# A fourth bank for scores and a new order of three engines in a graph attention kernel

**Trace summary.** One profiled execution on the slowest core, in us unless ns is written; L12 is line 12 of the kernel. 1 busy time (PEld: TensorE's weight loads), 2 busy tenths in 40 slices (PEclk: granted clock), 3 DMA queues, 4 the chain that ended last, 5 costly groups with the idle time before them and its releaser, 6 DMA issues.

```text
span 144.9 us, 3446 instructions
## 1 busy us (share of the span) xinstructions
PE 138.0 (95%) x983; PEld 124.4 (86%) x983; DVE 133.5 (92%) x457; ACT 132.1 (91%) x285; POOL 91.8 (63%) x157
## 2 busy tenths in 40 slices
PE   6998999999999999999999999999999999999950
PEld 5466998999999899999999999999999999989950
DVE  5579999999999999999999999999999989989983
ACT  4659999999999999999999999999999999899951
POOL 2102422781959779595959688695959589760971
PEclk9999999999999999999999999999999999999997
DMA  3999999398999797899979897999695202211025
GB/s 78 304 355 171 327 135 323 70 323 155 348 203 283 176 304 107 291 219 253 239 231 273 245 265 225 271 239 346 231 257 186 72 0 74 69 33 46 7 72 145
DMA packets 52928, 28.80 MB, mean 199 GB/s; under 512 B 28329, under 2 KB 44718, under 8 KB 52910
## 3 DMA queue, kind: packets, MB, share of 16 engines
q1 hardware_dynamic: 52618, 28.45, 73.9%
q10 hardware_dynamic: 292, 0.13, 0.3%
HBM read 24.38 MB, written 4.19 MB: 197 GB/s over the span
## 4 chain that ended last, share of the span: by engine, by line
PE 90%; DVE 3%; ACT 2%; DMA 2%; issue 1%; SPq 1%; POOL 0%; DVEq 0%
PE o_ps L511 37%; PE pT_ps L498 18%; PE ring L487 10%; PE ring L488 10%; PE ring L489 10%; PE ring L483 2%; DMA x_sb<-in_x_dram 2%; ACT near_sb L641 1%; PE ring L511 1%; DVE y_sb L923 1%; PE xT_ps L467 1%; ACT p_sb L648 0%; PE pT_ps L453 0%; DVE mean_var L935 0%; PE pT_ps L458 0%
## 5 line engine op out<-in xcount | busy, mean ns | idle before, releaser
L511 PE MATMUL o_ps<-x_sb,pT_sb 128*128 128x128 f32 x480 | 58.7, 275 | 0.0
L511 PEld LDWEIGHTS o_ps<-x_sb,pT_sb 128*128 128x128 f32 x480 | 57.3, 192 | 1.3
L648 ACT ACTIVATE p_sb<-e_sb,low_all 128x512 f32<-128x512 f32 x64 | 46.1, 724 | 0.0
L870 DVE CUSTOM_DVE_ANT_0 e_sb<-ring,near_sb 128x512 f32<-128x512 f32 x63 | 42.6, 679 | 1.2
L859 DVE SCALAR_TENSOR_TENSOR near_sb<-adj_sb,ring 128x512 f32<-128x512 int32 x57 | 38.6, 677 | 4.2 <-PE ring L483 1.4
L656 ACT COPY pT_sb<-pT_ps 128x512 f32<-128x512 f32 x62 | 36.2, 588 | 2.4 <-PE pT_ps L498 2.1
L641 ACT ACTIVATE ring<-ring,c_lift 128x512 f32<-128x512 f32 x57 | 37.0, 664 | 1.0 <-DVE near_sb L859 0.5
L498 PE MATMUL pT_ps<-ident,p_sb 128*128 128x128 f32 x248 | 36.8, 272 | 0.0
L498 PEld LDWEIGHTS pT_ps<-ident,p_sb 128*128 128x128 f32 x248 | 29.9, 142 | 4.7 <-ACT p_sb L648 0.6
L374 POOL TENSOR_TENSOR halves<-xT_rooted,halves 128x512 fp32r<-128x512 f32 x13 | 16.6, 1274 | 24.5 <-ACT halves L629 24.5
L487 PE MATMUL ring<-halves 128*128 128x512 f32 x60 | 27.5, 458 | 0.5 <-DVE low_all L870 0.5
(11 more groups left out here) (106 smaller groups left out, 113.9 us busy)
## 6 DMA issues: line engine op xcount, KB each, us to landing
adj_sb<-in_adj_dram SPq DMA_DIRECT2D x15, 1024.0 KB, 6.9
x_sb<-in_x_dram SPq DMA_DIRECT2D x15, 256.0 KB, 6.4
out_dram<-y_sb SPq DMA_DIRECT2D x15, 256.0 KB, 5.1
x_blk<-in_x_dram SPq DMA_DIRECT2D x52, 64.0 KB, 5.4
adj_sb<-in_adj_dram SPq DMA_DIRECT2D x4, 256.0 KB, 4.2
x_sb<-in_x_dram SPq DMA_DIRECT2D x2, 128.0 KB, 2.2
out_dram<-y_sb ACTq DMA_DIRECT2D x1, 128.0 KB, 1.9
out_dram<-y_sb SPq DMA_DIRECT2D x1, 128.0 KB, 1.9
```

The lines of the kernel that those rows point to most:

```text
L511: last = nc.tensor.matmul(to, pT_sb[b % 2][:, c, t, :], x_sb[b % XBUF][:, c, :], start=(c == 0), stop=(c == NT - 1))
L648: nc.scalar.activation(p_sb[k][:, t, :, :].rearrange("p c q -> p (c q)"), e_sb[k][:, t, :], ACT.Exp, bias=low_all[:, at:at + 1], scale=-1. ...
L870: nc.vector.tensor_tensor_reduce(out=e_sb[k][:, t, :], in0=score_bank(b, t), in1=near_sb[at % NEARBUF][:], scale=-SLOPE * BIG, scalar=3.0e ...
```

**Timings so far.**

| | us |
|---|---|
| median of 3 runs (lowest, highest) | 146.55 (146.52, 146.56) |
| profiled execution: its own time / its span in the trace | 146.65 / 144.9 |
| TensorE matmuls busy | 138.0 (95%) |
| VectorE busy | 133.5 (92%) |
| ScalarE busy | 132.1 (91%) |
| GpSimd busy | 91.8 (63%) |
| chain that ended last: share of TensorE | 90% |

**Computes.**

```python
# x: (16, 512, 128) f32, adj: (16, 512, 512) int32 with entries 0 or 1
def gnn(hidden, adj, A_interval, a_rel, t_rel, time_w):      # A_interval is adj
    e_struct = jnp.einsum('bid,bjd,rd->bijr', hidden, hidden, a_rel)
    tenc = jnp.cos(A_interval[..., None] * time_w)
    e_time = jnp.einsum('bijt,rt->bijr', tenc, t_rel)
    e = leaky_relu(e_struct + e_time, 0.2)
    idx = jnp.clip(adj - 1, 0, 4)[..., None]
    sel = jnp.take_along_axis(e, idx, axis=-1)[..., 0]
    alpha = jnp.where((adj >= 1) & (adj <= 5), sel, -9e15)
    alpha = softmax(alpha, axis=-1)
    return jnp.einsum('bij,bjd->bid', alpha, hidden)
out = layernorm(x + gnn(x, adj, adj, a_rel, t_rel, time_w), axis=-1, eps=1e-5)
```

**Patch.** From the fourth batch on (b = 3) tile t of every batch has a bank of its own for its scores: the three of the ring, and for t = 3 the bank `xT_ps`. A score then waits for the `add_up` of the same tile a batch before. TensorE's loop has one score, one transposition, three scores, one transposition, one weighing, two transpositions, three weighings. The loops of ScalarE and VectorE have the same operations in another order.

```diff
--- before.py
+++ after.py
@@ -27,6 +27,8 @@
     BLOCKBUF = 3
     HALFBUF = 3
     RING = 3
+
+    WIDE = 3
     NEARBUF = 4
 
 
@@ -145,6 +147,8 @@
         o_ps = [bank(f"o_ps{k}", [P, NT, P]) for k in range(2)]
 
         def score_bank(b, t):
+            if b >= WIDE:
+                return ring[t][:] if t < RING else xT_ps[:].rearrange("p t q -> p (t q)")
             return o_ps[1][:].rearrange("p t q -> p (t q)") if (b, t) == (0, 3) else ring[(NT * b + t) % RING][:]
 
 
@@ -475,7 +479,11 @@
                     pe.wait_ge(whole_dve, 2)
                 elif t == 0:
                     pe.wait_ge(signed_ready, b)
-                if NT * b + t >= RING and (b, t) not in ((0, 3), (1, 2)):
+                if b > WIDE:
+                    pe.wait_ge(low_ready, NT * b + t - NT + 1)
+                elif (b, t) == (WIDE, RING):
+                    pe.wait_ge(first_rest_ready, 2)
+                elif NT * b + t >= RING and (b, t) not in ((0, 3), (1, 2)):
                     pe.wait_ge(low_ready, NT * b + t - RING + 1)
                 to = score_bank(b, t)
                 if b == 0:
@@ -553,18 +561,16 @@
             weigh(1, 2)
             weigh(1, 3)
             for b in range(2, LAST):
+                score(b + 1, 0)
                 transpose_p(b, 0)
-                score(b + 1, 0)
+                for t in range(1, NT):
+                    score(b + 1, t)
                 transpose_p(b, 1)
-                score(b + 1, 1)
+                weigh(b, 0)
                 transpose_p(b, 2)
-                weigh(b, 0)
                 transpose_p(b, 3)
-                score(b + 1, 2)
-                score(b + 1, 3)
-                weigh(b, 1)
-                weigh(b, 2)
-                weigh(b, 3)
+                for t in range(1, NT):
+                    weigh(b, t)
             for t in range(NT):
                 transpose_p(LAST, t)
             for t in range(NT):
@@ -712,19 +718,19 @@
             exponents(2, 1)
             exponents(2, 2)
             for b in range(2, LAST):
+                exponents(b, 3)
                 copy_pT(b, 0)
-                exponents(b, 3)
+                lift(b + 1, 0)
                 copy_pT(b, 1)
-                lift(b + 1, 0)
+                lift(b + 1, 1)
                 copy_pT(b, 2)
-                lift(b + 1, 1)
+                lift(b + 1, 2)
                 copy_pT(b, 3)
                 exponents(b + 1, 0)
+                exponents(b + 1, 1)
+                lift(b + 1, 3)
                 if b + 3 < B:
                     high(b + 3)
-                lift(b + 1, 2)
-                lift(b + 1, 3)
-                exponents(b + 1, 1)
                 exponents(b + 1, 2)
             exponents(LAST, 3)
             for t in range(NT):
@@ -1018,23 +1024,22 @@
             for b in range(2, LAST):
                 if b + 3 < B:
                     turn_x(b + 3)
+                add_adj(b + 1, 0)
+                add_adj(b + 1, 1)
                 residual(b - 1, 0, 2)
-                add_adj(b + 1, 0)
+                add_adj(b + 1, 2)
+                row_stats(b - 1, 0, 1)
+                invert_sums(b)
+                add_up(b + 1, 0)
                 residual(b - 1, 2, 3)
-                add_adj(b + 1, 1)
-                add_up(b + 1, 0)
-                row_stats(b - 1, 0, 1)
+                add_up(b + 1, 1)
+                add_adj(b + 1, 3)
+                add_up(b + 1, 2)
+                row_stats(b - 1, 1, 2)
                 residual(b - 1, 3, 4)
-                add_up(b + 1, 1)
-                row_stats(b - 1, 1, 2)
-                add_adj(b + 1, 2)
-                row_stats(b - 1, 2, 3)
-                add_adj(b + 1, 3)
-                row_stats(b - 1, 3, 4)
-                add_up(b + 1, 2)
+                row_stats(b - 1, 2, 4)
+                add_up(b + 1, 3)
                 moments(b - 1)
-                add_up(b + 1, 3)
-                invert_sums(b)
```

**Outcome.** Run time went up by 1.4%.

| | us |
|---|---|
| median before (lowest, highest, 4 runs) | 146.55 (146.52, 146.56) |
| median after (lowest, highest, 4 runs) | 147.46 (147.36, 148.67) |
| ratio on record, with its 95% interval | 1.0142 (1.0081 to 1.0204) |
| profiled execution after: its own time / its span | 147.48 / 145.7 |

What follows compares the result with a forecast made beforehand. TensorE was taken to bound the middle (change 0); at the end GpSimd's +2.3 us less about 0.5 absorbed gave +1.8, 146.55 + 1.8 = 148.35. Predicted 148.2 us, range 147.4 to 148.9, slower with chance 0.86.

Steps and rivals of the forecast that it cites:

- Step 1: Middle batches: TensorE's transpositions, weighings and scores fill all 8.09 us, so new order and fourth bank move it by 0.
- Step 2: Last loop pass: second copy can't start before 3.7, last lift ends near 8.65, last add_up +1.4, late transpositions wait 0.9 us.
- Step 3: End: moments(13) stands behind the last add_up, so GpSimd's variance goes from 133.70 to about 136.0, +2.3 us.
- the case that GpSimd's chain doesn't bind: End: if GpSimd's chain of roots and normals doesn't set the finish, the cost is +1.0 to +1.4 us instead of +1.8.
- Step 4: Sum at the end: about 0.5 of GpSimd's 2.3 us is absorbed by waits, so +1.8 us.
- GpSimd's 2.3: End: the delay of GpSimd's variance in us, passed on through roots and normals that follow nearly back to back.
- VectorE's own tail: End: VectorE's last operations were claimed to come about 1.5 us later.

**Why the end pays and the middle doesn't, and where the forecast held.**

The forecast was 148.2 us (147.4 to 148.9), slower; the measured median was 147.46 against 146.55 before, and the ratio on record is 1.0142 (1.0081 to 1.0204), which agrees with 44 later executions of the kernel before; the two medians alone make 1.0062. The direction held. The median also lies in the range, but by 0.06 us only, and that is luck: it depends on how the executions started. The cost was forecast at 1.8 us and is 2.0 at equal start; the median moved by only 0.9, because of a cause that was not in the forecast. The one run after on the highest level, 148.67, stands 2.1 above the median before, which lay on the highest level too.

**Main cause.** The change makes the end stage, from the last batch's first transposition to the last instruction, 12.5 us long instead of 10.5, by the order of the three engines in the passes that lead to it: in the last one ScalarE's second copy stands behind three scores of TensorE, and what follows it, down to the last exponentials and the moments that GpSimd waits for, comes late. With one more warm-up matmul in both kernels a pair of executions had the same start, 27.48 and 27.49 us ahead of the loop: the changed kernel took 147.10 us and the kernel before 145.08, of which 117.8 and 115.7 from the loop's start on. With only the last loop pass put back into the old order on all three engines, the end stage was 11.15, so 1.35 of the 2.0 came back. With only the last batch moments moved ahead of the last add_up, 0.8 came back. The two overlap and don't add up.

**Step 1, TensorE bounds the middle and the new order can't shorten it: held.** TensorE had no gap in a batch before, 8.09 us, and has none after, 8.10. The fourth bank, used without any new order, left a pass at 8.09 and the end stage at 10.5 us (ratio 1.0003, 0.995 to 1.0056): no score had been waiting for a bank. ScalarE's waits for transpositions rose from 2.1 to 4.0 us in sum, and that costs nothing as long as TensorE stays dense.

**Step 2, ScalarE is late at the end, so the last add_up and exponentials are late: held, mechanism and size.** The forecast was that in the last pass the second copy can't start before 3.7 us, as it follows three scores, and that the last lift ends near 8.65. In the trace the pass begins at 125.09, the copy starts 3.69 later after a wait of 0.54 for its transposition, and the last lift ends at 133.72, 8.63 later. The chain that ended last runs over TensorE's scores, transpositions and first weighing of that pass and then over ScalarE's copies, exponentials and lifts. The last add_up was forecast 1.4 later and is 1.4 later, with the two traces aligned at the end of the loop. The waits of TensorE for the last two exponentials were put at 0.9 us in sum; its weight loads wait 0.68 + 0.43 = 1.1, and its last weighings start 1.1 later (135.88 against 135.95 in executions whose loops ended at 133.20 and 134.36). ScalarE also enters the last pass later than before, but that costs nothing in the changed kernel, as the wait of 0.54 comes after it.

What the forecast didn't have is that the new order also leaves VectorE late at the start of the last pass. It shows only when that pass is put back into the old order: 0.6 to 0.7 of the cost stayed, the weight loads still waited 0.28 and 0.29 us for the last two exponentials, and VectorE worked through the pass without a gap from an add_up that started 1.38 us late, where the kernel before had 0.70 us of idle time. One more pass in the old order did not mend that, since TensorE then lost 0.4 us at the change of orders. Which engine's order brings how much was not run one by one; it is read from the waits.

**Step 3, moments(13) behind the last add_up starves GpSimd: held.** VectorE idles 0.92 us ahead of that add_up, waiting for the lift, with the moments ready to go behind it. The Trainium skill says in "TensorE: Matmul & The Clock Gate", section "Architectural detail: the array is 16× 32×32, not 1× 128×128", that the queues of ScalarE and VectorE are strict FIFO; the trace agrees: the moments start at 134.37, with the end of the add_up, though their last statistics were taken by 132.84. GpSimd's variance(13) came 2.3 us later, as forecast. With this one call ahead of the add_up, 0.8 us came back (from the loop's start 117.0 against 117.8) and GpSimd waited for VectorE again. The 1.25 that stayed lies in the +1.0 to +1.4 that were forecast for the case that GpSimd's chain doesn't bind.

**Step 4, the size of the sum: +1.8 forecast, +2.0 measured.** The forecast took 0.5 of GpSimd's 2.3 as absorbed. That was too little for the last root: it ends 1.4 later (142.05 against 141.83, less the 1.16 by which the loop ended earlier). But ScalarE's part was not in the sum: it normalizes the four row tiles of batch 14 once GpSimd's shift is there and then the first two row tiles of the last batch, 2.2 later (141.88 against 140.86), and its store is now the last to be issued, at 142.78, where before it was SyncE's at 142.24. From the end of the loop that is 9.6 against 7.9, 1.7 later; the remaining 0.3 lies behind that issue, where the last store landed in 2.4 us instead of 1.9 and the stretch after it was about 0.2 shorter. VectorE's own tail, forecast 1.5 later, was 1.1 later (its last residual at 140.03 against 140.09, less the same 1.16).

**What the forecast didn't have: the start.** The two profiled executions differ by 1.25 us before the loop begins (29.15 and 27.90), where both kernels have the same instructions. In the slow start the first matmul of TensorE's first score takes 1192 ns, in the quick one 0.67 us and the next 592 ns; 1192 to 592 is the ratio of the levels of 1.2 and 2.4 GHz. The granted clock of the rows is 1.00 in both, so only the durations show it. TensorE had run the same eight and three warm-up matmuls and five transpositions until then, within 0.1 us of the same times. The Trainium skill says in "TensorE: Matmul & The Clock Gate", section "What's actually happening", that the window in which the activity is judged is free-running, so that the moment of the change depends on where the first matmul lands in it. The runs agree in so far as the moment varies with the same instructions: in eight profiled executions of this study the change came at three different moments, and the loop started at 27.5, 28.0 to 28.1 or 29.0 to 29.15 us, besides the changed kernel's own at 27.9, where the chain waited for adj to land at 14.32 us. The kernel before alone had levels at 144.6, 145.5 and 146.55 us in 44 executions. The first four executions of the kernel before all lay on the highest level and three of the four after on a lower one, and this hid more than half of the cost. That TensorE's pace alone makes the three levels of the kernel before is argued, not shown: no execution of its two lower levels was profiled.

**What to carry to other kernels.**

A loop that is dense on one engine can't gain from a new order, but it can lose at its end: the last pass has no next pass to hide a late operation of the other engines, so look up what each engine's last operations start for others, and move what is ready (here the moments) ahead of a call that waits. Before a difference of one per cent is believed, cut both traces at the same places; where the stage ahead of the loop differs with the same instructions, compare from the loop on. An order that keeps every engine within its budget may still leave one of them later in phase, and going back to the old order does not take that back at once: look for the engine that has no idle time left.

**What was not expected of the hardware.**

TensorE's pace in the first microseconds isn't reproducible: the same matmul at 5.4 us took 1.19 or 0.67 us and the one after it 1.06 or 0.59, both with a granted clock of 1.00, and the same kernel took 144.54 to 147.13 us in 19 executions on one chip. One more warm-up matmul in a wait of 0.2 us did not fix the pace: 6 of 10 executions of the kernel before with it still took 146.76 to 146.97.
